# Masking the transposed scores on VectorE and GpSimd instead of TensorE, with the high part moved to ScalarE

## The chip, the cores and the metric

One NeuronCore of a Trainium2 chip runs the whole program. TensorE (PE), VectorE (DVE), ScalarE (ACT), GpSimd (POOL) and SyncE (SP, which issues the DMAs here) each run their own list of instructions in order and meet at semaphores. The metric is the device time of one execution in microseconds, median over runs.

## The reference, cut to what matters

Input x is 16 batches of 256 tokens with 128 features. Four blocks follow each other, each as x + layernorm(block(layernorm(x))): a full attention of 16 heads of 8 features, a top-1 routed feed-forward of 8 experts, a causal attention, and a last feed-forward. The change concerns the causal attention:

```python
att = jnp.einsum('bhtd,bhsd->bhts', q, k) / math.sqrt(D)
att = jnp.where(causal, att, -jnp.inf)        # key s is seen by query t only if s <= t
att = jax.nn.softmax(att, axis=-1)
y = jnp.einsum('bhts,bhsd->bhtd', att, v)
```

## The kernel before, in words

The kernel is one hand-ordered program of five engine lists. Its stages in time are the full attention, the routing and the experts, the causal attention, and the last feed-forward.

Both attentions run the same software pipeline (`run_attention`). Iteration i works on six batches at once: it prepares batch i+4 (layernorm), projects batch i+3 (q, k, v), finds row maxima for batch i+2 and i+1, attends batch i, and finishes batch i-1. An iteration is cut into slots, 16 in the full attention and 12 in the causal one; a table `at` says in which slot each step stands. Every engine walks through the slots in order, so a wait in one slot holds everything behind it on that engine.

The steps that the change touches, with the lines of the kernel before:

- **Splitting q and k.** ScalarE copies q and k out of PSUM (`qk_out`, slot 2, L949 in the causal stage, L952 in the full one). VectorE casts them to bfloat16 (`split_hi`, L1155), and GpSimd makes the two lower parts (`split_low`, L777, L779, L781). SyncE stacks the parts through DRAM. These stacks are used from slot 7 of the next iteration on.
- **Row maxima.** TensorE multiplies q by k in 12 units per batch (`scores`, L1555 for the mask and L1558), VectorE takes the row maxima (`row_max`, L1163), GpSimd splits them (`split_max`, L790 to L796), TensorE transposes them in slot 9 (L1519), ScalarE copies them (L937) and one DMA puts them into the q stack (`shift`, L622). Slot 0 of the next iteration waits for that DMA.
- **Transposed scores.** TensorE makes k·q minus the row maximum (`scores_T`, 12 units per batch, L1578). In the causal stage one more product per unit, the identity times a constant tile `mask_k`, adds -1e30 where a key lies after a query (L1575): 256 columns in 8 units and 512 columns in 4 units of a batch. ScalarE takes the exponential into `probs` (L969, in the tile called stage).
- **Probabilities times values.** `p_v` (L1593) runs in pairs: m = 2 x quarter + kt, where kt = 0 is the first 128 keys and kt = 1 the last 128. The pair of a quarter stands in slots 4, 7, 10 and, for the last quarter, slot 1 of the next iteration. ScalarE copies the result out (`o_out`, L976), TensorE transposes it (L1603), VectorE normalises (L1179, L1183).
- **GpSimd's iteration** is, in this order: `split_low`, `route_post` (L748) in iterations that also bring in a block of the routed result, `split_max`, `route_add` (L757) in those iterations, `pre_norm` (L765 to L770), `post_norm` (L803 to L812). Result blocks come with iterations -3, -1, 1, 3, 5, 7 and 9.
- **Handing over to the last feed-forward.** `neighbours` puts the first block's layernorm ahead of iteration 15 (VectorE L1468 to L1417, GpSimd `ff_norm` L882 to L886), and the first block's choice of expert ahead of iteration 16 (VectorE `ff_route` L1423 to L1429, GpSimd `ff_copies` L891, L893).

## Time and profile before

| | |
|---|---|
| median of 3 runs (lowest to highest) | 954.4 us (953.95 to 959.42) |
| the profiled execution, its span | 955.02 us, 953.3 us |
| TensorE matmul busy | 811.4 us (85%), 7074 matmuls |
| VectorE busy | 555.3 us (58%) |
| ScalarE busy | 458.4 us (48%) |
| GpSimd busy | 450.8 us (47%) |
| mask product of the transposed scores, L1575 | 192 matmuls, 60.5 us busy |
| mean granted TensorE clock | 0.927 of full speed |

Shares of the whole span mix stages with different limits. The causal attention runs from about 470 to 760 us; the rows further down are taken from it. A line of the timeline gives start, duration, engine, line, operation, the tile written and the tiles read, the shape, the number of instructions merged in it, and, in square brackets, how long the engine sat idle before it and what ended that.

### The profile page before, as it was taken

The numbers are of one execution on the slowest core, as the hardware profiler recorded it, in microseconds if no ns is written. First come the engines' busy times: TensorE is split into PE (matmuls) and PEld (weight loads), VectorE is DVE, ScalarE is ACT, GpSimd is POOL, SyncE is SP. The second block draws the span as 40 slices with busy tenths as digits, with TensorE's granted clock in tenths as the row PEclk, the third lists the DMA queues.
The fourth block names the chain that finished last, engine by engine and source line by source line (L and its number), as shares of the span: only waits on it lengthen the run. The fifth ranks groups of instructions, "written<-read, shape, count | busy, mean of one in ns | idle before, by whom it ended". The sixth has DMA issues, their size and how long they took to land.

```text
span 953.3 us, 21704 instructions
## 1 busy us (share of the span) xinstructions
PE 811.4 (85%) x7074; PEld 578.4 (61%) x7074; DVE 555.3 (58%) x1631; ACT 458.4 (48%) x926; POOL 450.8 (47%) x646
## 2 busy tenths in 40 slices
PE   3799999999988419888357999999999899999995
PEld 2366666666656218777235666667676577777774
DVE  3778787888896373333247777787766522333321
ACT  2076676777755103333103555556565644444442
POOL 5335454545333216777345556564643444444440
PEclk8599999999998658999657999999999999999998
DMA  3454544444311026777743333333332000000000
GB/s 99 133 149 119 148 117 134 133 130 117 106 39 57 12 102 231 283 281 274 176 112 106 102 95 103 98 94 108 90 113 70 3 1 13 12 11 11 11 11 23
DMA packets 70857, 95.96 MB, mean 101 GB/s; under 512 B 8067, under 2 KB 58531, under 8 KB 66179
## 3 DMA queue, kind: packets, MB, share of 16 engines
q1 hardware_dynamic: 68291, 89.95, 31.0%
q0 software_dynamic: 2496, 5.12, 2.0%
q8 instruction: 39, 0.64, 0.3%
q14 instruction: 31, 0.25, 0.1%
HBM read 51.74 MB, written 19.33 MB: 75 GB/s over the span
## 4 chain that ended last, share of the span: by engine, by line
PE 54%; DMA 11%; DVE 11%; POOL 11%; issue 8%; SPq 3%; ACT 2%; POOLq 0%; DVEq 0%; ACTq 0%
PE banks L1768 8%; PE banks L1593 8%; PE banks L1759 8%; PE banks L1558 8%; PE banks L1578 7%; DMA q_stack<-qk_dram 5%; DVE nmax L1163 3%; DMA q_stack<-mT 3%; POOL routed_y L850 3%; PE banks L1535 3%; POOL work L843 3%; PE banks L1575 3%; PE banks L1555 2%; PE banks L1603 2%; SPq L642 1%
## 5 line engine op out<-in xcount | busy, mean ns | idle before, releaser
L1163 DVE TENSOR_REDUCE nmax<-banks 128x2 f32<-128x512 f32 (+1 forms) x448 | 298.6, 685 | 110.2 <-PE banks L1558 106.5
L969 ACT ACTIVATE stage<-banks 128x512 f32<-128x512 f32 x448 | 260.0, 598 | 140.5 <-PE banks L1578 136.9
L1558 PE MATMUL banks<-k_stack,q_stack 72*128 72x256 bf16 (+1 forms) x1024 | 181.0, 271 | 16.4 <-DMA q_stack<-qk_dram 8.5
L1578 PE MATMUL banks<-q_stack,k_stack 75*128 75x256 bf16 (+1 forms) x1024 | 172.8, 262 | 4.3 <-DMA q_stack<-mT 2.3
L1558 PEld LDWEIGHTS banks<-k_stack,q_stack 72*128 72x128 bf16 x1024 | 91.3, 101 | 56.8 <-DVE nmax L1163 26.6
L1593 PE MATMUL banks<-stage,v 128*32 128x256 f32 (+1 forms) x2048 | 124.3, 360 | 1.4 <-ACT stage L969 1.4
L1768 PEld LDWEIGHTS banks<-late 128*128 128x128 f32 x768 | 98.9, 192 | 38.2 <-issue 38.2
L1578 PEld LDWEIGHTS banks<-q_stack,k_stack 75*128 75x128 bf16 x1024 | 89.5, 98 | 49.7 <-issue 24.1
L777 POOL TENSOR_TENSOR work<-work 128x512 f32<-128x512 f32 x32 | 37.0, 1157 | 157.6 <-DVE work L1155 157.6
L1062 ACT ACTIVATE late<-banks,late 128x512 f32<-128x512 f32 x96 | 66.0, 688 | 82.7 <-PE banks L1759 82.7
L1768 PE MATMUL banks<-late 128*128 128x128 f32 x768 | 99.8, 275 | 0.0
L1759 PE MATMUL banks<-late 128*128 128x512 f32 x192 | 95.6, 593 | 0.0
L1593 PEld LDWEIGHTS banks<-stage,v 128*32 128x32 f32 x2048 | 53.6, 109 | 47.7 <-issue 15.2
L1555 PE MATMUL banks<-mask_q,ident_bf 128*128 128x256 bf16 (+1 forms) x192 | 61.8, 322 | 13.2 <-DVE nmax L1163 10.7
L1575 PE MATMUL banks<-mask_k,ident_bf 128*128 128x256 bf16 (+1 forms) x192 | 60.5, 315 | 3.2 <-DMA q_stack<-mT 2.2
L976 ACT ACTIVATE work<-banks 128x512 f32<-128x512 f32 x64 | 38.3, 598 | 49.3 <-PE banks L1593 49.3
L1434 DVE TENSOR_TENSOR late<-banks,late 128x512 f32<-128x512 f32 x8 | 5.5, 691 | 87.8 <-PE banks L1768 87.8
L1381 DVE TENSOR_SCALAR work<-banks,late 128x128 f32<-128x128 f32 x78 | 23.8, 348 | 55.4 <-PE banks L1693 53.1
L803 POOL TENSOR_TENSOR post_rstd<-post_ve,neg_half 128x2 f32<-128x2 f32 x32 | 22.6, 707 | 55.9 <-DVE post_nmean L1211 55.9
L897 POOL TENSOR_TENSOR late<-late,neg_half 128x4 f32<-128x4 f32 x8 | 8.1, 1017 | 85.9 <-DVE late L1444 85.9
L843 POOL DMA_INDIRECT work<-routed_x,token x39 | 37.9, 971 | 20.4 <-issue 11.3
L850 POOL DMA_INDIRECT routed_y<-stage,owner x39 | 38.5, 987 | 16.0 <-issue 8.5
(199 smaller groups left out, 1256.9 us busy)
## 6 DMA issues: line engine op xcount, KB each, us to landing
late<-late SPq DMA_DIRECT2D x39, 578.0 KB, 3.5
k_stack<-qk_dram SPq DMA_DIRECT2D x96, 192.0 KB
q_stack<-qk_dram SPq DMA_DIRECT2D x96, 192.0 KB
qk_dram<-work SPq DMA_DIRECT2D x64, 192.0 KB, 2.3
late<-L_ffn_W SPq DMA_DIRECT2D x16, 256.0 KB, 6.0
late<-routed_y SPq DMA_DIRECT2D x8, 256.0 KB, 4.7
out<-x SPq DMA_DIRECT2D x7, 256.0 KB, 2.3
x<-L_attn_x SPq DMA_DIRECT2D x3, 512.0 KB, 8.0
```

The lines of the kernel that those rows point to most:

```text
L843: pool.indirect_dma_start(s_x[:, ring, :], None, routed_x, bass.IndirectOffsetOnAxis(token[:, s:s + 1], 0))\
L850: pool.indirect_dma_start(routed_y, bass.IndirectOffsetOnAxis(owner[:, s:s + 1], 0), s_y[:, ring, :], None)\
L969: act.activation(probs[:, m % RING, j:j + heads, q0:SEQ], ps_st[:, a.bank(b, u, T_BANKS), 0:heads * (SEQ - q0)].rearrange("p (h q) -> p h ...
L1062: act.activation(f_h[:, u % 4, :], hidden_bank(u), ACT.Relu, bias=mb1[:, u // FC, u % FC:u % FC + 1])\
L1163: dve.tensor_reduce(nmax[:, b.pair, qt, h:h + heads], ps_s[:, a.bank(b, u, S_BANKS), :].rearrange("p (h k) -> p h k", h=heads), AX.X, ALU.max,
L1555: pe.matmul(bank[:, :, keys - P:keys], ident_bf[:], mask_q[:].unsqueeze(1).to_broadcast([P, heads, P]), start=True, stop=False, skip_group ...
L1558: last = pe.matmul(bank[:, h, :], q_stack[0:STACK, b.ring, h0 + h, qt * P:(qt + 1) * P], k_stack[0:STACK, b.ring, h0 + h, 0:keys], start=n ...
L1575: pe.matmul(bank[:, :, 0:P], ident_bf[:], mask_k[:].unsqueeze(1).to_broadcast([P, heads, P]), start=True, stop=False, skip_group_check=True)
L1578: last = pe.matmul(bank[:, h, :], k_stack[0:SHIFT + PARTS, b.ring, h0 + h, kt * P:(kt + 1) * P], q_stack[0:SHIFT + PARTS, b.ring, h0 + h, ...
L1593: last = pe.matmul(ps_o[VW * j:VW * (j + 1), quarter % 2, q0:SEQ], v[:, b.ring, kt, quarter * HPQ + j, :], probs[:, m % RING, j, q0:SEQ], ...
L1759: pe.matmul(hidden_bank(u), mw1[:, m, c * P:(c + 1) * P], f_xT[:, pair, m, :], start=True, stop=True)\
L1768: last = pe.matmul(y_bank(pair)[:, t, :], f_h[:, u % 4, t * P:(t + 1) * P], mw2[:, m, c, :], start=u == 0 and t == 0, stop=u == UNITS - 1, ...
```

## The change

The product L1575 goes. The transposed scores are then not masked before the exponential; instead, the 128 x 128 diagonal blocks of the probabilities are masked afterwards, in place, ahead of `p_v`. For kt = 0 VectorE does it (`mask_early`: the minimum with a tile that holds 1e30 where the key is allowed and 0 elsewhere, 4 heads x 128 queries per quarter). For kt = 1 GpSimd does it (`mask_late`: an affine select, 4 heads x 128 queries per quarter). `p_v` waits for the new semaphores and stands one slot later (5, 8, 11, and 2 of the next iteration), and `o_out` and the transposition of the second half move one slot with it. ScalarE takes over `split_hi` from VectorE, in both attentions. In iterations with a result block, `route_add` goes behind `pre_norm` on GpSimd, and VectorE's `route_post_norm` moves from slot 6 to slot 8.

```diff
-        self.pv_slot = [lasts[m + 1 - m % 2] + 2 for m in range(PVS)]
+        self.lasts = lasts
+        self.pv_slot = [lasts[m + 1 - m % 2] + (3 if causal else 2) for m in range(PVS)]
...
-            at = {"xn": 0, "qk": 2, "o_late": 3, "v": 6, "max": 9, "o_early": 10}
+            at = {"xn": 0, "qk": 2, "o_late": 4, "v": 6, "max": 9, "o_early": 10}
...
-        mask_k = sb("mask_k", [P, P], BF16)
+        mask_k = sb("mask_k", [P, P])
...
# GpSimd
+                def mask_late(b, quarter):
+                    m = quarter * TPB + 1
+                    wait_alone(pool, sig.probs, a.through(b, a.lasts[m]), consts)
+                    p = probs[:, m % RING, :, P:SEQ]
+                    pool.affine_select(out=p, in_=p, compare_op=ALU.is_ge, fill=0.0, base=0, pattern=[[0, HPQ], [1, P]],
+                                       channel_multiplier=-1).then_inc(sig.masked_late, 1)
...
+                    if a.causal and finish:
+                        mask_late(finish, 3)
+                    if a.causal and attend:
+                        mask_late(attend, 0)
                     if project:
                         split_low(project)
...
                     if result is not None:
                         route_post(result[0])
+                    if a.causal and attend:
+                        mask_late(attend, 1)
                     if fold_max:
                         split_max(fold_max)
...
+                    if a.causal and attend:
+                        mask_late(attend, 2)
+                    if prepare:
+                        pre_norm(prepare)
                     if result is not None:
                         route_add(result[0])
-                    if prepare:
-                        pre_norm(prepare)
                     if finish:
                         post_norm(finish)
# ScalarE
+                def split_hi(b):
+                    act.wait_ge(sig.qk_sb, 2 * (b.n + 1))
+                    after(act, sig.k_bounced, 16 * (b.n - 1))
+                    after(act, sig.q_bounced, 16 * (b.n - 1))
+                    act.activation(qk_parts[:, b.pair, :, 0, :], qk[:, b.pair], ACT.Copy).then_inc(sig.split_hi, 1)
...
-                        if slot == 2 and finish:
+                        if slot == a.at["o_late"] - 1 and finish:
                             o_out(finish, 1)
...
+                        if slot == a.at["qk"] + 1 and project:
+                            split_hi(project)
# VectorE
-            RESULT_SLOTS = {2: route_post_stats, 3: route_post_moments, 6: route_post_norm}
+            RESULT_SLOTS = {2: route_post_stats, 3: route_post_moments, 8: route_post_norm}
...
+                def mask_early(b, quarter):
+                    m = quarter * TPB
+                    dve.wait_ge(sig.probs, a.through(b, a.lasts[m]))
+                    p = probs[:, m % RING, :, 0:P]
+                    dve.tensor_tensor(p, p, mask_k[:].unsqueeze(1).to_broadcast([P, HPQ, P]), ALU.min).then_inc(sig.masked_early, 1)
...
-                        if slot == a.at["qk"] + 1 and project:
-                            split_hi(project)
+                        for quarter in range(QUARTERS if a.causal and attend else 0):
+                            if slot == a.lasts[quarter * TPB] + 1:
+                                mask_early(attend, quarter)
# TensorE
-                    if a.causal:
-                        pe.matmul(bank[:, :, 0:P], ident_bf[:], mask_k[:].unsqueeze(1).to_broadcast([P, heads, P]),
-                                  start=True, stop=False, skip_group_check=True)
...
-                    pe.wait_ge(sig.probs, a.through(b, a.pv_slot[m] - 2))
+                    pe.wait_ge(sig.probs, a.through(b, a.lasts[m]))
+                    if a.causal:
+                        pe.wait_ge(sig.masked_late if kt else sig.masked_early, b.x * QUARTERS + quarter + 1)
```

The order on GpSimd in an iteration without a result block. Before, from `split_low` to the beginning of `post_norm`:

```order
L777 TENSOR_TENSOR work<-work 128x512
L779 CAST work<-work 128x2x256
L781 TENSOR_TENSOR work<-work 128x2x256
L790 CAST nmax_parts<-nmax 128x2x16
L792 TENSOR_TENSOR nmax_rest<-nmax,nmax_parts 128x32
L794 CAST nmax_parts<-nmax_rest 128x2x16
L796 TENSOR_TENSOR nmax_parts<-nmax_rest,nmax_parts 128x2x16
L765 TENSOR_TENSOR rstd<-ve,neg_half 128x2
L766 TENSOR_TENSOR xn<-x,nmean 128x256
```

Now, the same stretch with the lines of the changed kernel (stage is the tile of the probabilities):

```order
L792 AFFINE_SELECT stage<-stage 128x4x128 x2
L780 TENSOR_TENSOR work<-work 128x512
L782 CAST work<-work 128x2x256
L784 TENSOR_TENSOR work<-work 128x2x256
L792 AFFINE_SELECT stage<-stage 128x4x128
L801 CAST nmax_parts<-nmax 128x2x16
L803 TENSOR_TENSOR nmax_rest<-nmax,nmax_parts 128x32
L805 CAST nmax_parts<-nmax_rest 128x2x16
L807 TENSOR_TENSOR nmax_parts<-nmax_rest,nmax_parts 128x2x16
L792 AFFINE_SELECT stage<-stage 128x4x128
L768 TENSOR_TENSOR rstd<-ve,neg_half 128x2
```

Four selects per batch have come in: the last quarter of the finishing batch and the first of the attended one ahead of `split_low`, the second ahead of the split of the maxima, the third ahead of `pre_norm`.

The order on GpSimd at the end of the causal stage, where `ff_norm` and `ff_copies` of the last feed-forward stand between the iterations. Before:

```order
L882 TENSOR_TENSOR late<-late,neg_half 128x4
L883 TENSOR_TENSOR xn<-x,late 128x512
L886 TENSOR_TENSOR xn<-xn,late 128x512
L803 TENSOR_TENSOR post_rstd<-post_ve,neg_half 128x2
L804 TENSOR_TENSOR o<-o,post_nmean 128x256
L808 TENSOR_TENSOR o<-o,post_rstd 128x256
L812 TENSOR_TENSOR x<-x,o 128x256
L891 TENSOR_TENSOR late<-xn,late 128x512
L893 TENSOR_TENSOR late<-xn,late 128x512
```

Now:

```order
L901 TENSOR_TENSOR late<-late,neg_half 128x4
L902 TENSOR_TENSOR xn<-x,late 128x512
L905 TENSOR_TENSOR xn<-xn,late 128x512
L792 AFFINE_SELECT stage<-stage 128x4x128 x4
L814 TENSOR_TENSOR post_rstd<-post_ve,neg_half 128x2
L815 TENSOR_TENSOR o<-o,post_nmean 128x256
L819 TENSOR_TENSOR o<-o,post_rstd 128x256
L823 TENSOR_TENSOR x<-x,o 128x256
L910 TENSOR_TENSOR late<-xn,late 128x512
L912 TENSOR_TENSOR late<-xn,late 128x512
L792 AFFINE_SELECT stage<-stage 128x4x128
```

The select of the last quarter of batch 14 (the first of the four) stands behind `ff_norm`, and that of batch 15 (the last row) behind `ff_copies`.

## Rows read from the trace of the kernel before

**Rows 1.** Busy time by stretch: length, PE, PEld, DVE, ACT, POOL, clock, DMA.

```profile
682.09:697.59 15.50, 15.37 (x180) 11.01 (x176) 11.15 (x31) 9.47 (x18) 8.32 (x14) 1.00 0.34 103
600.33:616.95 16.62, 15.17 (x172) 10.97 (x172) 13.22 (x41) 9.38 (x18) 10.53 (x16) 1.00 0.34 103
```

**Rows 2.** Timeline of TensorE: a 512-column mask product and what follows it.

```profile
682.33 0.39 PE L1575 MATMUL banks<-mask_k,ident_bf 128*128 128x512 bf16 x1
682.55 0.39 PE L1578 MATMUL banks<-q_stack,k_stack 75*128 75x128 bf16 x4
```

**Rows 3.** Timeline of GpSimd: where `split_low` starts in five iterations.

```profile
600.33 1.15 POOL L777 TENSOR_TENSOR work<-work 128x512 f32<-128x512 f32 x1 [5.52 <-DVE work L1155]
...
616.95 1.16 POOL L777 TENSOR_TENSOR work<-work 128x512 f32<-128x512 f32 x1 [4.20 <-DVE work L1155]
...
632.89 1.15 POOL L777 TENSOR_TENSOR work<-work 128x512 f32<-128x512 f32 x1 [5.50 <-DVE work L1155]
...
682.09 1.16 POOL L777 TENSOR_TENSOR work<-work 128x512 f32<-128x512 f32 x1 [4.20 <-DVE work L1155]
...
697.59 1.16 POOL L777 TENSOR_TENSOR work<-work 128x512 f32<-128x512 f32 x1 [5.28 <-DVE work L1155]
```

**Rows 4.** Timeline of GpSimd: the rest of the iteration that starts at 682.09.

```profile
685.27 0.21 POOL L790 CAST nmax_parts<-nmax 128x32 bf16<-128x32 f32 x1
...
687.39 0.71 POOL L765 TENSOR_TENSOR rstd<-ve,neg_half 128x2 f32<-128x2 f32 x1 [0.85 <-DVE nmean L1147]
...
689.39 0.71 POOL L803 TENSOR_TENSOR post_rstd<-post_ve,neg_half 128x2 f32<-128x2 f32 x1
...
691.59 0.72 POOL L812 TENSOR_TENSOR x<-x,o 128x256 f32<-128x256 f32 x1
```

**Rows 5.** Timeline of GpSimd: the two extra steps of an iteration with a result.

```profile
603.41 1.02 POOL L748 TENSOR_TENSOR r_rstd<-r_ve,neg_half 128x4 f32 x1
...
606.27 1.26 POOL L757 TENSOR_TENSOR x<-x,late  x1 [0.60 <-DVE late L1127]
```

**Rows 6.** Timeline of TensorE and ScalarE: the last `p_v` of a batch, then `o_out`.

```profile
692.70 0.86 PE L1593 MATMUL banks<-stage,v 128*32 128x256 f32 x16
...
693.62 0.60 ACT L976 ACTIVATE work<-banks 128x512 f32<-128x512 f32 x1 [0.55 <-PE banks L1593]
```

**Rows 7.** Groups of instructions on GpSimd, by shape: busy us, mean ns, idle before.

```profile
L779 POOL CAST work<-work 128x512 bf16<-128x512 f32 x32 | 19.5, 610 | 4.2
...
L858 POOL TENSOR_SCALAR_AFFINE_SELECT work<-work 128x256 bf16<-128x256 bf16 x2 | 1.2, 628 | 0.0
L728 POOL TENSOR_SCALAR_AFFINE_SELECT ident<-ident 128x128 f32<-128x128 f32 x1 | 0.3, 293 | 0.2 <-POOL rank_i L726 0.2
```

**Rows 8.** Groups on VectorE, by shape, columns as in rows 7.

```profile
L1155 DVE CAST work<-work 128x512 bf16<-128x512 f32 x32 | 13.4, 418 | 21.5 <-ACT work L949 11.9 <-ACT work L952 9.6
...
L1423 DVE TENSOR_TENSOR late<-xn,late 128x512 f32<-128x512 f32 x16 | 10.3, 688 | 39.3 <-POOL xn L886 39.3
```

**Rows 9.** Line L1103 alone: least, median and greatest duration in ns.

```profile
L1103 DVE TENSOR_TENSOR r_ve<-r_mv,gate_eps x8: 164/814/931, 464.7 to 665.8; 128x4 f32<-128x4 f32 x4, 128x4 f32 x4
```

**Rows 10.** Timeline of VectorE: one instance of L1103, near 600 us.

```profile
600.68 0.81 DVE L1103 TENSOR_TENSOR r_ve<-r_mv,gate_eps 128x4 f32 x1
```

**Rows 11.** Timelines of VectorE, GpSimd and TensorE at the end of the stage.

```profile
752.28 0.16 DVE L1417 TENSOR_SCALAR late<-late 128x4 f32<-128x4 f32 x1
...
759.40 1.28 DVE L1423 TENSOR_TENSOR late<-xn,late 128x512 f32<-128x512 f32 x2
...
754.70 1.04 POOL L886 TENSOR_TENSOR xn<-xn,late 128x512 f32<-128x512 f32 x1
...
763.34 1.27 POOL L893 TENSOR_TENSOR late<-xn,late 128x512 f32<-128x512 f32 x1
...
751.78 0.86 PE L1593 MATMUL banks<-stage,v 128*32 128x256 f32 x16
...
765.59 2.74 PE L1759 MATMUL banks<-late 128*128 128x512 f32 x6
```

More of the change, by code:

```diff
@@ L86, in __init__ @@
         self.pv_done = sem("a_pv_done")
+        self.masked_early = sem("a_masked_early")
+        self.masked_late = sem("a_masked_late")
         self.o_sb = sem("a_o_sb")
@@ L717, in _ @@
             pool.memset(mask_q[:], 0.0).then_inc(consts_pool, 1)
-            pool.memset(mask_k[:], 0.0).then_inc(consts_pool, 1)
+            pool.memset(mask_k[:], -MASKED).then_inc(consts_pool, 1)
             pool.memset(neg_half[:], -0.5).then_inc(consts_pool, 1)
@@ L732, in _ @@
                                pattern=[[-1, P]], channel_multiplier=1).then_inc(consts_pool, 1)
-            pool.affine_select(out=mask_k[:], in_=mask_k[:], compare_op=ALU.is_ge, fill=MASKED, base=0,
+            pool.affine_select(out=mask_k[:], in_=mask_k[:], compare_op=ALU.is_ge, fill=0.0, base=0,
                                pattern=[[1, P]], channel_multiplier=-1).then_inc(consts_pool, 1)
@@ L1147, in pre_moments @@
                     dve.tensor_scalar(nmean[:, q, :], mv[:, q, :, 0], -1.0, None, ALU.mult).then_inc(sig.pre_ve, 1)
-                def split_hi(b):
-                    q = b.pair
-                    dve.wait_ge(sig.qk_sb, 2 * (b.n + 1))
-                    after(dve, sig.k_bounced, 16 * (b.n - 1))
-                    after(dve, sig.q_bounced, 16 * (b.n - 1))
-                    dve.tensor_copy(qk_parts[:, q, :, 0, :], qk[:, q]).then_inc(sig.split_hi, 1)
                 def row_max(b, u):
@@ L1573, in scores_T @@
                     bank = ps_st[:, a.bank(b, u, T_BANKS), 0:heads * (SEQ - q0)].rearrange("p (h q) -> p h q", h=heads)
-                    if a.causal:
-                        pe.matmul(bank[:, :, 0:P], ident_bf[:], mask_k[:].unsqueeze(1).to_broadcast([P, heads, P]),
-                                  start=True, stop=False, skip_group_check=True)
                     for h in range(heads):
                         last = pe.matmul(bank[:, h, :], k_stack[0:SHIFT + PARTS, b.ring, h0 + h, kt * P:(kt + 1) * P],
-                                         q_stack[0:SHIFT + PARTS, b.ring, h0 + h, q0:SEQ], start=not a.causal, stop=True,
-                                         skip_group_check=a.causal)
+                                         q_stack[0:SHIFT + PARTS, b.ring, h0 + h, q0:SEQ], start=True, stop=True)
                     last.then_inc(sig.st_ps, 1)
```

## The prediction, as it was put on record before the changed kernel ran

> **What bounds the kernel now.** I read the busy time by stretch first, then the timelines of TensorE and GpSimd inside one iteration of the causal stage, since only that stage loses the product. In an iteration without a result block TensorE is busy 15.37 of 15.50 us at a granted clock of 1.00, while VectorE has 11.15 and GpSimd 8.32 [rows 1]: its columns set the pace. In an iteration with a result block TensorE is busy 15.17 of 16.62 us and VectorE 13.22; there VectorE's extra work shows. The intervals from one split_low to the next are 16.62 us with a result, 15.94 for the one behind it, and 15.50 once the results are over [rows 3]. Each time GpSimd had been idle for 4.20 to 5.52 us before split_low, waiting for VectorE's cast [rows 3].
>
> **What is removed from TensorE.** A 512-column mask product takes 0.22 us of the stream (682.33 to the next instruction at 682.55) [rows 2]; one of 256 columns half of that. Per batch 4 x 0.22 + 8 x 0.11 = 1.8 us. If nothing took its place, the 15.50 us would become 13.7.
>
> **What GpSimd gets.** Four selects of 4 x 128 elements per batch. The trace has selects of 128 elements at 0.293 us and of 256, in 32 rows of 8, at 0.628, and a one-input cast of 512 at 0.610 [rows 7]. The cast is the lower bound, twice the 256-element select, 1.26 us, the upper. At 128 elements a select is a single row, and 0.293 lies close to what the cast of 512 would give at a common start-up; rows of 8 are what the new select does not have. I take 0.83 with the wait in front of it, nearer the cast.
>
> **The ring that this closes.** GpSimd's list is in order, and the select of the last quarter now releases the last p_v of a batch in slot 2. Behind that p_v ScalarE stands with o_out, then an exponential, then the new split_hi, and GpSimd's split_low waits for split_hi. So one select leads back to GpSimd. I add up one turn, from the start of split_low:
> - split_low 3.18 (682.09 to 685.27) [rows 3, 4];
> - split of the maxima 1.27 (685.27 to 686.54, where the 0.85 of idle time begins) [rows 4];
> - pre_norm 2.00 (687.39 to 689.39), post_norm 2.92 (to 691.59 + 0.72) [rows 4];
> - three selects on this way, 3 x 0.83 = 2.5;
> - from the last select to split_low: half a pair of p_v and its way to ScalarE 0.5 (o_out starts 0.92 after a whole pair starts), o_out 0.60, the exponential 0.60, split_hi 0.60, together 2.3 [rows 6]. split_hi reads SBUF, and I price it as this 512-element copy; at the worst 0.25 more. The fourth select (first quarter) hides here.
>
> That is 14.2 us. The 0.85 of idle time before pre_norm is filled, so it is not counted.
>
> **What VectorE gets.** Four minima of 512 elements with both inputs in SBUF, against the cast of 0.418 that leaves; the same shape with both inputs in SBUF takes 0.688 [rows 8]. VectorE's sum is 11.15 - 0.42 + 2.75 = 13.5 us plus waits, less than the ring, so I cost it at nothing as work. But such an instruction meets GpSimd: L1103, four elements wide, takes 0.164 us at the least and 0.814 in the median [rows 9], and the one at 600.68 ends at 601.49, when GpSimd's L777, begun at 600.33, is over [rows 3, 10]. So VectorE waits for GpSimd's instruction to end, and four minima may cost it up to 4 x 1.15 more, some 2 us on average (half an instruction): 15.5, close under the ring. No row shows GpSimd held by VectorE; the bounds are 0 and 0.69 for each of the three minima that fall into GpSimd's busy part. I take 0.5, nearer the upper, because whoever holds the inputs when VectorE waits must be the same thing that VectorE then holds. The ring becomes 14.2 + 1.5 = 15.7 us.
>
> The Trainium skill, page "SBUF — State Buffer", section "Who interferes with whom", says that a VectorE instruction with two SBUF inputs and a GpSimd instruction that reads SBUF exclude each other, and that the later one waits for the whole of the other. The trace agrees for VectorE's side (0.81 against 0.164 us). By that rule in full the hold would be 0.69, the ring 16.2 and the total some 7 us above my forecast.
>
> **Iterations with a result** add L748 and L757, 1.02 + 1.26 and their gaps, 2.4 us [rows 5], to the same ring: 18.1 us. That route_add now follows pre_norm changes nothing of this sum; route_post_norm, two slots later, still ends before GpSimd comes to it.
>
> **The sum in the causal stage.** Five intervals with a result and an attended batch (1, 3, 5, 7, 9): 18.1 - 16.62 = +1.4 each, +7.2. Five behind or before them (0 to 8): 15.7 - 15.94, -1.4 in all. Batches 10 and 11: 15.7 - 15.50, +0.3. In batches 12 to 14 pre_norm and then split_low are gone, the ring is open, and TensorE's 1.8 us count, less VectorE's minima: I take 0.8 each, -2.4 (bounds 0 and -5.4).
>
> **The handover.** Ahead of iteration 15 GpSimd has ff_norm, which waits for VectorE's ff_stats and ends at 755.74; VectorE was ready at 752.44, so 3.3 us later [rows 11]. Before, p_v of batch 14 ran at 751.78, undisturbed [rows 11]. Now its last quarter waits for a select behind ff_norm, and VectorE has one more minimum (0.69) ahead of ff_stats: the select ends at 755.74 + 0.69 + 0.83 = 757.3, and TensorE, which reaches the second half of the pair at 752.3, stands for 5.0 us. Iteration 15 goes through its exponentials as before, 5.0 later; then VectorE does its last minimum and ff_route (from 759.40 before, now from about 759.4 + 0.8 + 5.0 = 765.2), GpSimd ff_copies, the last select, and only then p_v, o_out, a transposition and the first transposition of the feed-forward. ff_route and ff_copies took 5.2 (759.40 to 764.61) [rows 11]; so 765.2 + 5.2 + 0.83 + 0.5 + 0.7 + 0.7 = 773.1, and with one transposition and one copy out the first product at 774.2. Before, it started at 765.59 [rows 11]. That is +8.6 us; if one of the two waits is hidden, +3.6.
>
> **Elsewhere.** In the full attention the cast only moves from VectorE to ScalarE, which has idle time there; VectorE's lateness there costs TensorE a little, so I take -1 (bounds +2 and -4).
>
> Together 7.2 - 1.4 + 0.3 - 2.4 + 8.6 - 1 = +11.3 us on the profiled 955.0, so 966.3; the median of the runs shown is 0.6 below that execution, so 966 against 954.4.
>
> **The rivals.**
> - *GpSimd is not held by VectorE's minima* (hold 0). Then the ring has 14.2, and another path ends last: from the split of the maxima (over at 686.54) to the next p_v at 692.70 are 6.2 us [rows 4, 6], now a slot of 1.3 us longer; with 2.3 + 3.18 + 0.83 + 1.27 ahead of it, 15.05. So -0.9 x 5 and -0.45 x 2; with a result 16.6, no change; the rest stays: -0.5, or 954. This is the side that is not slower, and it decides from a hold of about 0 on. For it: no row shows GpSimd held. Against: rows 9 and 10. Chance 0.22, 946 to 960.
> - *TensorE's columns go in full.* 1.8 x 15 off, with the handover still paid: -27 + 8.6 - 1, or 935. The ring would have to be under 13.7 us; its terms other than selects and holds are 11.7, so select and hold together under 0.68, the cheapest row for the select with no hold at all. Chance 0.14.
> - *The select costs its upper bound.* 0.43 x 3 x 12 = +15, or 981; VectorE would then wait longer, too. Chance 0.17, from 974 up.
> - *My forecast*: 0.47, 958 to 974, by 0.2 in the select or the hold (3 x 12 x 0.2 = 7 us), or a partly hidden handover.
>
> **How the numbers follow.** 1% (9.5 us) is about what a measurement of this kernel can tell from no change. Slower by more: most of my own case above 964 (0.29) and the dear select (0.17), 0.46. Within 1%: the rest of mine (0.18) and nearly all of the first rival (0.20), 0.38. Faster: 0.16. The range leaves out the full TensorE gain and the dearest selects: 945 to 984.
>
> **What would show it.** L1575 gone and TensorE's p_v waiting for GpSimd's select, once per iteration, in slot 2; split_low waiting for ScalarE's split_hi some 1.5 us and no longer 4 to 5; intervals near 15.7 and 18.1; selects at 0.6 to 0.8 us; minima lasting over 0.7 where GpSimd is busy, and GpSimd's steps stretched beside them; two pauses of TensorE of about 5 us around iterations 15 and 16. I am wrong if the selects stand idle before their exponentials, if p_v never waits for masked_late, or if the intervals fall to 14 us.

## The result, and the profile after

The changed kernel takes **973.76 us** (median of 4 runs, 973.54 to 973.9), beside 956.91 us for the kernel before in the same pairing. The ratio is **1.0179, 95% interval 1.0141 to 1.0218**: slower by 1.8%. The forecast was 966 us with a range of 945 to 984, and 0.46 on slower by over 1%.

The profiled execution spans 971.8 us, 18.5 more than before. I cut both spans at the same marks: the starts of the first `split_low` of the causal stage, of the one in iteration 0 and of the one in iteration 12 (the last), and the first product of the last feed-forward:

| us | before | after | difference |
|---|---|---|---|
| up to the first `split_low` | 476.62 | 474.37 | -2.3 |
| on to that of iteration 0 | 42.63 | 41.36 | -1.3 |
| **middle**: iteration 0 to iteration 12 | 193.85 | 200.49 | +6.6 |
| **end**: iteration 12 to the first feed-forward product | 52.49 | 67.75 | +15.3 |
| the rest | 187.7 | 187.8 | +0.1 |

The first line says little: over the eleven kernels of this case that run the same full attention (with ScalarE's cast) it lies between 473.2 and 480.9 us. A single profile's span is uncertain by that much, so I read middle and end.

By stretch, as in [rows 1] (length, PE, PEld, DVE, ACT, POOL, clock, DMA), for two plain iterations and two with a result:

```profile
598.64:619.22 20.58, 17.56 (x164) 11.40 (x162) 16.26 (x45) 9.74 (x20) 13.99 (x20) 0.83 0.29 90
619.22:634.07 14.85, 13.99 (x164) 9.75 (x160) 13.83 (x37) 9.68 (x20) 11.43 (x18) 1.00 0.31 95
634.07:651.65 17.58, 14.45 (x164) 9.62 (x162) 16.42 (x45) 9.60 (x20) 13.98 (x21) 1.00 0.34 100
...
686.87:701.58 14.71, 14.01 (x164) 9.83 (x162) 13.31 (x34) 9.66 (x20) 11.52 (x19) 1.00 0.32 98
```

A plain iteration is 0.8 to 1.2 us shorter than before. An iteration with a result is longer, and in two sizes: 17.6 to 17.8 us at a mean granted clock of 1.00, 20.4 to 20.6 at 0.83. VectorE is busy 16.42 of 17.58 us there; in [rows 1] it was 13.22 of 16.62.

TensorE's waits between 535 and 715 us (the line that waits, what it waits for: us in all, times, longest):

```profile
PE banks L1583 <- DVE nmax L1183: 17.8, 26, 2.0
PE banks L1603 <- DMA q_stack<-mT: 0.9, 4, 0.2
```

TensorE (L1583 is the first product of a group of scores) now waits for VectorE's maxima. No wait of `p_v` (L1619) for a select stands there: in this stretch there is none of 0.2 us or more. The longest waits for a maximum come once in each result iteration. VectorE, timeline near 606 us:

```profile
605.63 0.68 DVE L1183 TENSOR_REDUCE nmax<-banks 128x4 f32<-128x512 f32 x1
606.23 0.68 DVE L1192 TENSOR_TENSOR stage<-stage,mask_k 128x512 f32<-128x512 f32 x1
606.83 1.69 DVE L1155 TENSOR_SCALAR late<-late,r_nmean,r_rstd  x4
608.44 1.27 DVE L1183 TENSOR_REDUCE nmax<-banks 128x4 f32<-128x512 f32 x2
```

TensorE in the same time:

```profile
605.77 0.38 PE L1603 MATMUL banks<-q_stack,k_stack 75*128 75x256 bf16 x2
...
609.18 0.28 PE L1583 MATMUL banks<-mask_q,ident_bf 128*128 128x256 bf16 x1 [1.92 <-DVE nmax L1183]
609.29 0.38 PE L1586 MATMUL banks<-k_stack,q_stack 72*128 72x256 bf16 x2
...
610.57 0.61 PE L1603 MATMUL banks<-q_stack,k_stack 75*128 75x256 bf16 x2
```

A minimum (L1192) and the four instructions of `route_post_norm` (L1155) stand between two maxima, 2.2 us in all, and TensorE stands for 1.92. I call what stands between two maxima in this way VectorE's pile. Behind this pause two products of L1603 (the same shape, at 605.77 and at 610.57) take 0.61 us in place of 0.38: the granted clock is half. In the kernel before it stood at 1.00 from 517 to 946 us. By stretch, near the first such place:

```profile
538.00:541.00 3.00, 1.08 (x14) 0.79 (x13) 3.00 (x8) 1.19 (x2) 2.37 (x4) 1.00 0.21 36
...
544.00:547.00 3.00, 3.00 (x14) 2.36 (x13) 1.38 (x2) 1.26 (x3) 1.87 (x4) 0.50 0.52 158
```

VectorE is busy 3.00 of 3.00 us, TensorE 1.08; then TensorE runs at 0.50, which is 1.2 instead of 2.4 GHz.

The end of the stage, which answers to [rows 11], TensorE:

```profile
763.57 0.65 PE L1619 MATMUL banks<-stage,v 128*32 128x128 f32 x8 [5.29 <-POOL stage L792]
...
778.92 0.65 PE L1619 MATMUL banks<-stage,v 128*32 128x128 f32 x8 [6.01 <-POOL stage L792]
...
783.97 2.45 PE L1785 MATMUL banks<-late 128*128 128x512 f32 x5
```

GpSimd:

```profile
759.25 1.39 POOL L901 TENSOR_TENSOR late<-late,neg_half 128x4 f32<-128x4 f32 x1 [2.22 <-DVE late L1445]
...
762.79 1.22 POOL L792 TENSOR_SCALAR_AFFINE_SELECT stage<-stage 128x512 f32<-128x512 f32 x2
...
776.92 1.26 POOL L912 TENSOR_TENSOR late<-xn,late 128x512 f32<-128x512 f32 x1
778.13 0.64 POOL L792 TENSOR_SCALAR_AFFINE_SELECT stage<-stage 128x512 f32<-128x512 f32 x1
```

Twice `p_v` stands for a select (L792) that stands behind feed-forward steps (L901 to L905, then L910 and L912) in GpSimd's list, 5.29 and 6.01 us.

### The profile page after: what moved, and what is told of

It is laid out like the page before. It is cut to its first block, busy times and chain, and to the rows that moved or that the text cites. A ratio compares the mean times of both kernels' runs of the same rounds, so it can differ in the third digit from the quotient of the medians.

```text
span 971.8 us, 21697 instructions
## 1 busy us (share of the span) xinstructions
PE 807.0 (83%) x6882; PEld 567.6 (58%) x6882; DVE 587.3 (60%) x1663; ACT 469.5 (48%) x958; POOL 503.0 (52%) x710
## 4 chain that ended last, share of the span: by engine, by line
PE 48%; DVE 15%; DMA 11%; issue 10%; POOL 9%; SPq 3%; ACT 2%; DVEq 0%; POOLq 0%; ACTq 0%
PE banks L1794 8%; PE banks L1785 7%; PE banks L1619 7%; PE banks L1586 7%; PE banks L1603 6%; DMA q_stack<-qk_dram 5%; DVE nmax L1183 5%; DMA q_stack<-mT 3%; PE banks L1563 3%; POOL routed_y L869 3%; POOL work L862 3%; PE banks L1583 2%; PE banks L1629 2%; DVE stage L1192 1%; SPq L645 1%
## 5 line engine op out<-in xcount | busy, mean ns | idle before, releaser
L1586 PE MATMUL banks<-k_stack,q_stack 72*128 72x256 bf16 (+1 forms) x1024 | 183.1, 273 | 16.1 <-DMA q_stack<-qk_dram 7.8
L1603 PE MATMUL banks<-q_stack,k_stack 75*128 75x256 bf16 (+1 forms) x1024 | 176.9, 268 | 7.3 <-DMA q_stack<-mT 5.1
L1619 PE MATMUL banks<-stage,v 128*32 128x256 f32 (+1 forms) x2048 | 130.0, 371 | 12.2 <-POOL stage L792 11.3
L1603 PEld LDWEIGHTS banks<-q_stack,k_stack 75*128 75x128 bf16 x1024 | 84.0, 100 | 59.9 <-issue 36.7
L1619 PEld LDWEIGHTS banks<-stage,v 128*32 128x32 f32 x2048 | 54.5, 112 | 63.6 <-issue 34.0
L1583 PE MATMUL banks<-mask_q,ident_bf 128*128 128x256 bf16 (+1 forms) x192 | 64.3, 335 | 27.0 <-DVE nmax L1183 20.1
L792 POOL TENSOR_SCALAR_AFFINE_SELECT stage<-stage 128x512 f32<-128x512 f32 x64 | 40.7, 642 | 27.3 <-ACT stage L995 27.1
L1192 DVE TENSOR_TENSOR stage<-stage,mask_k 128x512 f32<-128x512 f32 x64 | 49.5, 774 | 0.8 <-ACT stage L995 0.8
L862 POOL DMA_INDIRECT work<-routed_x,token x39 | 37.9, 971 | 20.4 <-issue 11.3
```

Source lines behind the costliest of these rows:

```text
L792: pool.affine_select(out=p, in_=p, compare_op=ALU.is_ge, fill=0.0, base=0, pattern=[[0, HPQ], [1, P]], channel_multiplier=-1).then_inc(sig ...
L862: pool.indirect_dma_start(s_x[:, ring, :], None, routed_x, bass.IndirectOffsetOnAxis(token[:, s:s + 1], 0))\
L1192: dve.tensor_tensor(p, p, mask_k[:].unsqueeze(1).to_broadcast([P, HPQ, P]), ALU.min).then_inc(sig.masked_early, 1)
L1583: pe.matmul(bank[:, :, keys - P:keys], ident_bf[:], mask_q[:].unsqueeze(1).to_broadcast([P, heads, P]), start=True, stop=False, skip_group ...
L1586: last = pe.matmul(bank[:, h, :], q_stack[0:STACK, b.ring, h0 + h, qt * P:(qt + 1) * P], k_stack[0:STACK, b.ring, h0 + h, 0:keys], start=n ...
L1603: last = pe.matmul(bank[:, h, :], k_stack[0:SHIFT + PARTS, b.ring, h0 + h, kt * P:(kt + 1) * P], q_stack[0:SHIFT + PARTS, b.ring, h0 + h, ...
```

## The experiments

My theory at this point: the end pays for the place of the selects; the result iterations pay for VectorE's pile, and some of them for a half clock after the pause; GpSimd's ring does not set the pace. Rivals: the loop's turn makes three iterations long; GpSimd sets the pace after all; the reordered steps, not the masks, cost the time. All ratios are to the kernel before.

| kernel | ratio, 95% interval | middle | end |
|---|---|---|---|
| before | 1 | 193.85 | 52.49 |
| changed | 1.0179 (1.0141 to 1.0218) | 200.49 | 67.75 |
| e1 select first | 1.0131 (1.0074 to 1.0187) | 200.24 | 58.27 |
| e2 columns kept | 1.0156 (1.0097 to 1.0215) | 200.04 | 66.62 |
| e3 norm spread | 1.0214 (1.0148 to 1.0279) | 208.55 | 67.59 |
| e4 order only | 0.9980 (0.9937 to 1.0023) | 191.66 | 53.02 |
| e5 all but the masks | 0.9896 (0.9827 to 0.9964) | 187.81 | 52.16 |
| e6 three selects | 0.9927 (0.9893 to 0.9961) | 187.14 | 53.46 |
| e7 minima only | 1.0014 (0.9977 to 1.0051) | 199.79 | 54.65 |
| e8 selects only | 1.0013 (0.9965 to 1.0061) | 187.20 | 61.79 |
| e9 three selects, norms dealt | 0.9890 (0.9853 to 0.9927) | 183.41 | 53.34 |
| e10 cast back | 1.0233 (1.0182 to 1.0284) | 201.60 | 68.54 |
| e11 norms dealt, no mask | 0.9930 (0.9895 to 0.9966) | 188.07 | 53.22 |
| e12 four selects | 0.9896 (0.9862 to 0.9929) | 183.91 | 52.84 |

### e1: the last select ahead of the feed-forward steps

```diff
                     if a.causal and finish:
                         mask_late(finish, 3)
+                    if a.causal and i == BATCHES - 1:
+                        ff_norm(0)
+                    if a.causal and i == BATCHES:
+                        ff_copies(0)
...
-                if i == BATCHES - 1:
-                    ff_norm(0)
-                if i == BATCHES:
-                    ff_copies(0)
```

> The changed kernel with one thing altered: at the end of the causal stage GpSimd applies the last quarter's select ahead of ff_norm (iteration 15) and ahead of ff_copies (iteration 16). Theory (the handover is paid because p_v stands behind feed-forward steps in GpSimd's list): both pauses of TensorE, 5.29 and 6.01 us, go, the first feed-forward product starts 9 to 13 us earlier than in the changed kernel, 961 to 965 us. Rival (the feed-forward's own path, ff_stats to ff_norm to ff_route to ff_copies, ends last anyway): only the first pause is recovered, 3 to 6 us, 968 to 971 us.

The end fell from 67.75 to 58.27 us, 9.5 less, inside the expected 9 to 13. The total did not follow: 971.3 us missed 961 to 965, and is 2.5 us under the changed kernel's median (some 4.6 by the ratios, whose intervals overlap), which is the size that the rival had. In the profiles the rest is lost mainly ahead of the stage: this one enters it at 480.10 us, 5.7 later than the changed kernel's, after a mean granted clock of 0.52 between 300 and 330 us where the other had 0.72. So e1 shows the price of the place in the end alone; e8 against e6 repeats it in the total. The waits that are left:

```profile
765.84 0.66 PE L1619 MATMUL banks<-stage,v 128*32 128x128 f32 x8 [2.66 <-POOL stage L792]
...
777.21 0.63 PE L1777 MATMUL banks<-ident,late 128*128 128x128 f32 x4 [1.93 <-POOL late L914]
```

The first is for iteration 15's own first select, which still follows ff_norm. The second is the feed-forward's own chain: there `ff_copies` ends last, as in e6, where the same wait is 1.9. To that extent the rival holds.

This kernel has the changed kernel's middle, instruction for instruction, and so answers the question of the loop. Its five result intervals (iterations 1, 3, 5, 7, 9):

```profile
535.82:554.80 18.98, 15.94 (x164) 10.60 (x161) 16.31 (x45) 9.81 (x20) 14.01 (x21) 0.91 0.32 98
...
569.72:588.83 19.11, 16.03 (x164) 10.53 (x162) 16.50 (x45) 9.73 (x20) 14.03 (x20) 0.91 0.30 95
...
603.70:624.27 20.57, 17.56 (x164) 11.47 (x161) 16.25 (x45) 9.73 (x20) 13.99 (x20) 0.83 0.30 92
...
639.19:659.53 20.34, 17.29 (x164) 11.35 (x161) 16.29 (x45) 9.73 (x20) 14.02 (x20) 0.83 0.31 91
...
674.42:691.95 17.53, 14.43 (x164) 9.65 (x161) 16.37 (x45) 9.59 (x20) 13.94 (x20) 1.00 0.35 103
```

In the changed kernel's profile iterations 1, 5 and 9 were long, here 5 and 7 are, 1 and 3 half so, and 9 is not. The length goes with the granted clock and not with the place in the loop: 17.5 to 17.8 us at 1.00, 19.0 to 19.1 at 0.91, 20.3 to 20.6 at 0.83. So the half clock goes with some 1.5 or 2.9 us where it comes.

### e2: TensorE's columns put back

```diff
+                    if a.causal:
+                        pe.matmul(bank[:, :, 0:P], ident_bf[:], mask_q[:].unsqueeze(1).to_broadcast([P, heads, P]),
+                                  start=True, stop=True)
                     for h in range(heads):
```

> The changed kernel with TensorE's columns put back: each group of transposed scores gets a product of as many columns as the old mask product had, whose result the scores then overwrite; the minima and selects stay. Theory (iterations 1, 5 and 9 are long because TensorE's pauses there are followed by half the granted clock): with fewer and shorter pauses the half-clock stretches between 520 and 720 us go, the intervals of iterations 1, 5, 9 fall from 20.5 to 17.5 to 18.5, like 3 and 7, while the plain ones rise from 14.8 to 15.5 to 16.2; total within 4 us of the changed kernel. Rival (the loop's turn at iterations 2, 6 and 10 makes them long): 1, 5 and 9 stay 2.8 us longer than 3 and 7, and the total rises by 6 to 10 us.

The result intervals came to 17.7 to 18.0 us and one of 19.35 at a clock of 0.91, the plain ones to 15.5 to 15.8; the total, 974.65 us, is that of the changed kernel. Iterations 1, 5 and 9 came down to the length of 3; the one with the half clock is now iteration 7. The longest wait for a maximum is 1.8 us, in place of 2.0, and the waits sum to 11.0 us in place of 17.8. Two things follow. Plain iterations are 0.7 to 1 us shorter in the changed kernel because of TensorE's columns, as forecast. Result iterations get next to nothing from fewer columns: 17.7 to 18.0 with them, 17.6 to 17.8 without, at full clock; the columns that are saved become pause. The half clock came in one of five here, in three of five in the changed kernel and in four of five in e1; these are too few to show how much the columns alone do to it.

### e3: the pile behind the minimum dealt out

```diff
-            RESULT_SLOTS = {2: route_post_stats, 3: route_post_moments, 8: route_post_norm}
+            RESULT_SLOTS = {2: route_post_stats, 3: route_post_moments,
+                            9: lambda k, pair: route_post_norm(k, pair, range(0, TPK // 2)),
+                            10: lambda k, pair: route_post_norm(k, pair, range(TPK // 2, TPK))}
```

> The changed kernel with VectorE's route_post_norm (four instructions, 1.7 us, in slot 8 right behind a minimum of 0.67 us) dealt out: two of them in slot 9, two in slot 10. Theory (TensorE's pause of 1.9 us ahead of the next scores in a result iteration is this pile, and the half clock follows the pause): TensorE's longest wait for nmax falls from 2.0 to 1.2 us or less, no half-clock stretch is left between 520 and 700 us, all five result intervals come to 16.5 to 17.3 us, total 8 to 13 us less, 961 to 966 us. Rival (loop turn): intervals 1, 5, 9 stay above 19.5 and the total falls by 0 to 3 us. Rival (the order of two queues, GpSimd's chain, sets result intervals): 17.8 us stay, total falls by 0 to 2 us.

The first half came true: the longest wait for a maximum fell from 2.0 to 0.9 us. The time did not: 981.73 us, and every result interval 18.8 to 19.2. TensorE's waits between 535 and 705 us:

```profile
PE banks L1620 <- POOL stage L792: 10.4, 5, 2.1
PE banks L1584 <- DVE nmax L1184: 8.9, 24, 0.9
```

One of the five, and GpSimd's wait that leads to it:

```profile
622.10 0.43 PE L1620 MATMUL banks<-stage,v 128*32 128x128 f32 x8 [2.08 <-POOL stage L792]
```

```profile
616.48 1.26 POOL L760 TENSOR_TENSOR x<-x,late  x1 [1.42 <-DVE late L1155]
```

GpSimd's `route_add` (L760) waits for the later `route_post_norm`, `post_norm` stands behind it, and the last quarter's select behind that: now `p_v` waits for it, once in each result iteration. This is one leg of the prediction's ring, from the select through `p_v` to `split_low`, which starts at 624.35, 2.25 us after this `p_v`. But the delay comes in from VectorE's later `route_post_norm`, not from GpSimd's own turn, and in plain iterations `p_v` waits for no select. In the changed kernel this leg is slack. The half clock follows these pauses too, into the plain iterations (mean clock 0.86 to 0.92 in five of them).

### e4 and e5: the other parts of the change without the masks

e4 alters only the order in the kernel before (`pre_norm` ahead of `route_add`, `route_post_norm` from slot 6 to 8). e5 also has ScalarE do the cast.

```diff
+                    if prepare:
+                        pre_norm(prepare)
                     if result is not None:
                         route_add(result[0])
-                    if prepare:
-                        pre_norm(prepare)
```

On ScalarE in e5, with the like lines of VectorE taken out:

```diff
+                        if slot == a.at["qk"] + 1 and project:
+                            split_hi(project)
```

> The kernel before with the change's other two parts only: the high part cast by ScalarE, and on GpSimd pre_norm ahead of route_add with route_post_norm in slot 8; the masks stay on TensorE. Theory (the 3.5 us gained at the start of the causal stage come from this order, and in steady state TensorE's columns bound): first split_low to that of batch 0 3 us shorter, plain intervals unchanged at 15.5, result intervals 16 to 16.6, total 3 to 6 us under the kernel before. Rival (the start was gained by the masks): total within 1.5 us of the kernel before.

> The kernel before with only the order altered: GpSimd's pre_norm ahead of route_add, route_post_norm in slot 8; the cast stays on VectorE. In e5 result intervals had fallen from 16.6 to 15.6 us. Theory (VectorE, rid of the cast, lets the result iterations go): the order alone leaves result intervals at 16.2 to 16.7 us and the total within 3 us of the kernel before. Rival (the order on GpSimd did it): result intervals 15.5 to 15.9 us, total 6 to 9 us under the kernel before, as in e5.

e5 took 948.1 us, better than expected; e4 953.89, which is no measurable difference to before. Of the shorter middle the order gives 2.2 us (193.85 to 191.66) and the cast 3.9 (191.66 to 187.81). The result intervals are 16.6 us before and 16.2 to 16.3 in e4, as the theory there had it. In e5 result intervals are as short as plain ones, 15.6 to 15.7 in four of five, with TensorE nearly always busy:

```profile
629.05:644.70 15.65, 15.49 (x174) 11.00 (x172) 12.94 (x40) 9.91 (x20) 10.56 (x17) 1.00 0.35 105
```

So of the 1 us by which result iterations are shorter in e5 than before, the order is worth 0.4 and taking the cast off VectorE 0.6. The gain at the start that I had taken for the order's is nothing in e4 (42.61 against 42.63 us) and 0.7 in e5, not 3. So without the masks the change is a gain of 1.0%, and the masks cost the rest: against e5 the changed kernel has +12.7 us in the middle and +15.6 at the end. The masks are taken here together with the later slot of `p_v`, which no run tests by itself.

### e6, e7, e8: which half of the masks costs what

Each gives part of the masks back to TensorE as mask products; EARLY are the quarters that VectorE does, LATE those of GpSimd. In the changed kernel both are (0, 1, 2, 3).

```diff
+EARLY, LATE = (), (0, 1, 2)            # e6
+EARLY, LATE = (0, 1, 2, 3), ()         # e7
+EARLY, LATE = (), (0, 1, 2, 3)         # e8
...
+                    product = a.causal and m // TPB not in (LATE if kt else EARLY)
+                    if product:
+                        pe.matmul(bank[:, :, 0:P], ident_bf[:], mask_p[:].unsqueeze(1).to_broadcast([P, heads, P]),
+                                  start=True, stop=False, skip_group_check=True)
```

> The changed kernel with part of its masks given back to TensorE: all first-key-tile masks and the last quarter's are mask products again, only quarters 0 to 2 of the second key tile are GpSimd selects. Theory (what costs is VectorE's load and the handover; three selects fit into GpSimd's 4 us of idle time): intervals 14.8 to 15.2 us plain and 15.0 to 15.6 with a result, no half-clock stretch between 530 and 760 us, last stretch to the first feed-forward product 50 to 53 us, total 936 to 944 us. Rival (GpSimd's chain is the bound in the changed kernel): result intervals 16.5 us or more, total 948 us or more.

> The changed kernel with the four selects given back to TensorE as mask products; VectorE keeps its four minima. Theory (VectorE is what the result iterations wait for): result intervals 16.8 to 18 us with TensorE's waits for nmax of 1 to 2 us, plain 15 to 15.3, the end back at 52 to 55 us, total 948 to 958 us. Rival (VectorE has room, only GpSimd's steps matter): result intervals 15.6 us or less, total under 945 us.

> The changed kernel with the four minima given back to TensorE as mask products; GpSimd keeps its four selects, the last quarter's behind ff_norm and ff_copies. Theory: result intervals 15.2 to 16 us, plain 14.9 to 15.2, none with half the clock, but the end still 62 to 68 us, total 948 to 957 us: the difference to e6 is the handover, 9 to 14 us. Rival (a closed ring of GpSimd through p_v and split_hi): result intervals 17 us or more, and p_v waits for selects in every iteration.

One result interval of e7 by stretch:

```profile
598.93:616.28 17.35, 14.97 (x165) 10.11 (x164) 15.86 (x45) 9.69 (x20) 11.61 (x16) 1.00 0.33 104
```

And of e8:

```profile
597.33:613.90 16.57, 14.98 (x173) 10.61 (x171) 13.62 (x36) 9.80 (x20) 12.94 (x20) 1.00 0.35 103
```

The *minima* (e7) alone bring the result intervals of the changed kernel, 17.35 us at full clock and 18.9 to 21.7 below it (the longest has a wait of 2.49 us for the DMA of the q stack in it), and its middle (199.79); the plain ones are 15.1 to 15.3. The *selects* (e8) alone leave the middle at 187.20 and the clock at 1.00, but an end of 61.79 us. The forecast for the sums held for e7 (957.9) and just missed for e8 (959.05). The difference between e8 and e6 is the last quarter's select: 8.3 us of end, nothing in the middle (187.20 against 187.14), and 7.7 in the total.

e6 missed: 951.4 us, result intervals 16.5 us and not 15.0 to 15.6. TensorE waits there five times for a maximum, some 1.04 us each, behind the same pile (VectorE, then TensorE):

```profile
604.86 1.75 DVE L1162 TENSOR_SCALAR late<-late,r_nmean,r_rstd  x4
```

```profile
607.26 0.28 PE L1590 MATMUL banks<-mask_q,ident_bf 128*128 128x256 bf16 x1 [1.04 <-DVE nmax L1190]
```

The three kernels also price the hold of GpSimd. Groups of instructions by shape between 530 and 705 us (count, busy us, mean ns, idle before), the changed kernel's GpSimd:

```profile
L792 POOL TENSOR_SCALAR_AFFINE_SELECT stage<-stage 128x512 f32<-128x512 f32 x40 | 25.1, 635 | 2.2 <-ACT stage L995 2.0 <-issue 0.2
L784 POOL TENSOR_TENSOR work<-work 128x512 bf16<-128x512 f32 x11 | 14.6, 1331 | 0.9
...
L769 POOL TENSOR_TENSOR xn<-x,nmean 128x256 f32<-128x256 f32 x10 | 8.8, 884 | 0.0
```

The same two lines in e8, which has no minima:

```profile
L789 POOL TENSOR_TENSOR work<-work 128x512 bf16<-128x512 f32 x11 | 12.7, 1155 | 0.9
...
L774 POOL TENSOR_TENSOR xn<-x,nmean 128x256 f32<-128x256 f32 x11 | 6.7, 613 | 0.0
```

And the changed kernel's minimum:

```profile
L1192 DVE TENSOR_TENSOR stage<-stage,mask_k 128x512 f32<-128x512 f32 x41 | 32.4, 791 | 0.0
```

VectorE does hold GpSimd: 1331 against 1155 ns, 884 against 613. In e7, with minima and no selects, the two are 1331 and 863.

### e9, e11, e12: a version that beats both

The rule from e3 and e6: deal the pile out, but not where GpSimd has no slack. e9 is e6 with one of the four instructions in each of slots 8 to 11 and `route_add` behind `post_norm`; e11 is the same edit on e5; e12 is e9 with the fourth select, put ahead of the feed-forward steps as in e1.

```diff
+            def norm_tile(t):
+                return lambda k, pair: route_post_norm(k, pair, (t,))
...
+            RESULT_SLOTS = {2: route_post_stats, 3: route_post_moments, **{8 + t: norm_tile(t) for t in range(TPK)}}
...
                     if finish:
                         post_norm(finish)
+                    if result is not None:
+                        route_add(result[0])
```

> The kernel of e6 (three selects, all else on TensorE) with VectorE's route_post_norm dealt out, one of its four instructions in each of slots 8 to 11, and GpSimd's route_add behind post_norm. Theory (in e6 a result iteration is 1.5 us longer than a plain one because scores wait 1.04 us for the maximum behind those four instructions): result intervals 15.0 to 15.6 us, plain 14.9 to 15.1, middle of the stage (first split_low of batch 0 to that of batch 12) 181 to 183 us against 187.1, total 943 to 947 us. Rival (VectorE's sum over the whole iteration bounds it, not the pile): result intervals 16.2 us or more, total as e6. Rival (GpSimd's ring closes as in e3): p_v waits for selects, intervals 16 us or more.

> The kernel of e5 (no mask moved) with route_post_norm dealt out over slots 8 to 11 and route_add behind post_norm, as in e9. Theory (in e5 TensorE's columns bound both kinds of iteration, so no pile shows): result intervals 15.4 to 15.7, total within 2 us of e5; so what e9 gains over e6 is not this edit by itself. Rival (the edit helps anyway): 3 us or more below e5.

> The kernel of e9 with the fourth select as well (the last quarter's), and as in e1 this select ahead of ff_norm and ff_copies in GpSimd's list. Theory (the last quarter's select costs the handover only by its place in the list): the stretch from batch 12 to the first feed-forward product 52 to 55 us as in e9 and not 61.8 as in e8, plain intervals 14.7 to 15.0, middle 180 to 183.5 us, total within 4 us of e9, 940 to 946 us. Rival (the fourth select closes GpSimd's ring through the last p_v): p_v waits for selects in the result iterations, result intervals 16 us or more, total above e9 by 3 us or more.

e9 takes **944.63 us**, as expected. Four of five result intervals from iteration 1 on are 15.5 to 15.7 us (one of 16.49, with a wait of 1.22 us for the DMA of the q stack), and no product of TensorE waits for a maximum any more between 535 and 715 us. One of them by stretch:

```profile
660.37:675.86 15.49, 15.03 (x172) 10.64 (x170) 13.30 (x36) 9.86 (x20) 12.31 (x20) 1.00 0.34 103
```

The middle, 183.41, is 3.7 under e6 and 4.4 under e5 (a little above the 181 to 183 expected). e11 comes out as e5, 188.07 against 187.81 in the middle: dealing out the pile is worth nothing as long as TensorE's columns bound. e12 has an end of 52.84 against e8's 61.79, so the last quarter's select costs nothing at the right place in the list; but its result intervals are 15.8 to 15.9, with `p_v`'s weight loads waiting up to 0.6 us for selects, and nothing is gained over e9. By their medians e5, e9 and e12 cannot be told apart; each is about 1% under the kernel before and 2.8% under the changed one (0.989 / 1.018).

### e10: the cast back on VectorE

The changed kernel with these lines of its diff undone, that is, with `split_hi` back in VectorE's list at the same slot:

```diff
-                act.activation(qk_parts[:, b.pair, :, 0, :], qk[:, b.pair], ACT.Copy).then_inc(sig.split_hi, 1)
...
+                dve.tensor_copy(qk_parts[:, q, :, 0, :], qk[:, q]).then_inc(sig.split_hi, 1)
```

> The changed kernel with the cast of the high part back on VectorE, masks and order as changed. Theory (VectorE is the bound in result iterations, ScalarE not): result intervals without half clock rise from 17.6 to 18.0 to 18.6, plain ones by 0 to 0.4, half-clock stretches at least as many, total 3 to 10 us above the changed kernel. Rival (split_hi on ScalarE, behind o_out and an exponential, closes GpSimd's ring and so sets the pace): intervals shorter than in the changed kernel, total 3 us or more below it.

977.55 us, 1.0233 against 1.0179: the direction expected, at the lower end. Plain intervals rose by 0.6 us, more than the 0.4 allowed, to 15.4 to 15.5 in iterations 2 to 8; the one result interval at full clock was 17.40, not longer, against the theory's 18.0 to 18.6. Four of five result iterations had the half clock. So VectorE's 0.42 us count in plain iterations too. In result iterations its sum is not what bounds, as more work in another slot did not lengthen the one that can be compared; where the pile stands is. And `split_hi` on ScalarE closes no ring: with it gone nothing got faster.

## Why the prediction was right, and where its steps were not

The number was near and the side was right, but terms that missed in opposite directions are under it, and that they partly cancel is luck.

1. **TensorE bounds plain iterations.** Confirmed: putting the columns back costs 0.7 to 1 us (e2). The rival by which they go in full, 13.7 us and 935 in all, fell at 14.6 to 15.0: VectorE's work counts there (e10).
2. **The select at 0.83 us** was taken too high: 0.635, close to its lower bound, the cast at 0.610 [rows 7]. The dear select (rival) fell.
3. **The hold of GpSimd by VectorE's minima** exists, at half the size taken: 0.18 + 0.27 + 0.26 us on the three steps it meets (L784, L769, L819: 1331 against 1155, 884 and 876 against 613 in e8), 0.7 and not 1.5 in a plain iteration (in one with a result L751 adds 0.45, 1463 against 1014). The rival that GpSimd is not held fell as well. The Trainium skill's page "SBUF — State Buffer", section "Who interferes with whom", has the later one wait for the rest of the other's instruction; e7 and e8 agree that GpSimd is held, while the full 0.69 us on each of three steps, which the sum by that rule had, did not come.
4. **The ring through p_v** as what sets the pace is the step that failed. With the measured terms one turn is 14.2 - 0.6 + 0.7 = 14.3 us, under the 14.6 to 15.0 that plain iterations take, and in the middle `p_v` waited for no select, which I had named as a sign of being wrong. Plain intervals fell by 7.2 us in all where I had -1.1. That `p_v` can come to wait for a select in the middle is shown by e3, with VectorE behind it; that the whole ring can set the pace, no run shows.
5. **VectorE's extra work "at nothing"** failed too. In result iterations TensorE waits for its pile: VectorE is busy 16.42 of 17.58 us, the interval is 17.35 with the selects gone (e7) and 16.5 with the minima gone (e8). My 18.1 for these iterations was near the 17.6 to 17.8 for the wrong reason. And the order of `route_add`, which I had as changing nothing, together with the cast is worth 6 us in the middle (e4, e5); the changed kernel hides that gain.
6. **The clock** was not in the forecast at all. Three result iterations are 2.6 to 3.0 us longer at a mean clock of 0.83, 8.6 us in the middle (20.61 + 20.58 + 20.41 less three times 17.68). Result intervals so come to +13.8 where I had +7.2.
7. **The handover.** Its mechanism and its price were right: two pauses of 5.29 and 6.01 us behind ff_norm and ff_copies, and 8.3 to 9.5 us for the place of the selects (e8 against e6, e1) where I had 8.6. The rest of the end was mis-sized: -2.4 for batches 12 to 14 did not come. Seven us of the end stand beyond the select's place (15.3 - 8.3). With the minima alone 2.2 of them are there (54.65 against 52.49 before), with three selects alone 1.0 (53.46; the kernels without any mask moved lie between 52.16 and 53.22). The other 4 or so come only with both, in a stretch where the changed kernel's clock is at half four times between 736 and 784 us; the first time follows a wait of 2.65 us for the DMA of the q stack. What causes this share was not tested by itself and stays open.
8. **The start**: the -1 for "elsewhere" cannot be told from how the first line varies.

In sum: -7.2 + 13.8 in the middle where I had -1.1 + 7.2, and +15.3 at the end where I had +6.2; my errors of -6.1, +6.6 and +9.1 partly cancel. What I named as signs: the pauses around iterations 15 and 16 and the stretched GpSimd steps came; `split_low` waiting 1.5 us for `split_hi` came in part (1.7 to 2.7, and 3.9 to 4.3 where the clock was at half); `p_v` waiting once per iteration did not.

## What to carry to other kernels

Work taken off the engine that bounds is worth only what the next engine can follow, and that is read where its instructions are piled up between two that the first one waits for, as well as from its sum over the iteration; here an iteration with 1.2 us of VectorE's time free still stopped TensorE for 1.9. An instruction moved to an in-order engine inherits everything ahead of it in that list, at the seams of the program above all; ask for each seam what stands there. A change of several parts is worth taking apart: here two of three gained 1% and the third cost 2.8%.

## What the runs showed of the hardware

A pause of TensorE costs more than its length where the clock follows it down. In the changed kernel, e1, e2 and e7 the longest waits for a maximum are 1.6 to 2.0 us, and in 11 of their 20 result iterations from the first on the mean granted clock fell to 0.76 to 0.91. Ten of these were 1.4 to 3.0 us longer than those at 1.00; the eleventh, in e7, was 4.3 longer, with a wait of 2.49 us for a DMA in it. In before, e6 and e8, with waits of up to 0.8, 1.0 and 1.3 us, the clock stayed at 1.00 there. That the pause brings the fall is read from the order in time and from these counts; no run alters the clock by itself. Equal pauses in the same code were followed by it in one iteration and not in another, and in other iterations of the next execution (e1 against the changed kernel); what picks them these runs leave open.
